# Gathers ahead of scatters in an expert layer, position tables made a layer earlier, and a decoder mask added on VectorE

### Which function is being tuned?

```python
# layer 0, feed-forward: top 2 of 8 experts with a capacity, F = 512
y = x + sum_k p_k * (gelu(xn @ w_gate[e_k]) @ w_down[e_k])    # tokens over the capacity are dropped
# layer 2, self-attention: 16 heads, causal
logd = -log(1 + decay[h] * distance)                         # decay = softplus(decay_raw)
p = softmax(q k^T * scale + logd)
# layer 2, cross-attention: a whole decoder block, 16 heads of 64
sim = where(mask, -max, q k^T * scale); o = softmax(sim) @ v  # self, then context, then fc1, gelu, fc2
```

### What was edited?

In `dispatched` every expert has its own gather buffer (in the normalised rows and their transpose), all gathers are issued before the first scatter, and results overwrite the gathered rows. The one-hot rows are built eight at a time, the product `ids` moves from GpSimd to VectorE, and the rank matmuls of the first choice start before the second choice is known. The position tables are made in `experts` of layer 1, mostly on ScalarE, with a logarithm and an Exp where `alw` was a reciprocal. In the decoder the queries are prescaled with a minus sign; VectorE adds the mask, keeps the sum in `prob` and takes its minimum in one pass; Exp runs in place with scale -1; the weighted values come at the end of a pair's turn. Branches for a routing that no layer uses are deleted.

```diff
 # dispatched
-        xg = [sb(f"xg{i}", [P, PER, D]) for i in range(XG)]
+        xg = [xn[:, e, :, :] for e in range(NC)] + [xnT[:, e, :].rearrange("p (t d) -> p t d", d=D) for e in range(E - NC)]
-        y = [sb(f"y{i}", [P, PER, D]) for i in range(2)]
+        y = xg
...
-            for e in range(XG):
+            for e in range(E):
                 gather(e)
...
             for e in range(E):
                 scatter(e)
-                if e + XG < E:
-                    gather(e + XG)
...
+            dve.wait_ge(high_done, 1)
+            dve.tensor_tensor(ids[:, :, 1, :], high_hot[:, :, :], kt_id[:, :].unsqueeze(2).to_broadcast([P, NK, SLOT_TILES]),
+                              ALU.mult).then_inc(ids_tile, 1)
             dve.wait_ge(iota_bf, 1)
-            for k in range(NK):
-                dve.tensor_scalar(low_hot[:, k, :], row_iota[:, :], low[:, k:k + 1], None, ALU.is_equal).then_inc(hot, 1)
+            for k in range(0, NK, HOT):
+                dve.tensor_tensor(low_hot[:, k:k + HOT, :], row_iota[:, :].unsqueeze(1).to_broadcast([P, HOT, P]),
+                                  low[:, k:k + HOT].unsqueeze(2).to_broadcast([P, HOT, P]), ALU.is_equal).then_inc(hot, 1)
...
+            pe.wait_ge(masks, 1)
+            pe.matmul(tp[:, 0:NT * E], tri[:, :], mask_bf[:, 0:NT, :].rearrange("p t e -> p (t e)"), start=True, stop=False)
+            earlier(0, NT, NK)
+            earlier(0, 1, NT)
+            for i in range(1, NT):
+                earlier(i, i + 1, NK)
             pe.wait_ge(masks, 2)
...
 # experts of layer 1, ScalarE
+            if decay_raw is not None:
+                decays()
+                position_logs(range(4))
             for c in range(NC):
                 act.wait_ge(xnT_psum.sem, xnT_psum.at(c))
                 act.activation(xnT[:, c, :], t_banks[c][:, :], ACT.Copy).then_inc(xnT_done.sem, 1)
+            if decay_raw is not None:
+                position_logs(range(4, H))
             act.wait_ge(rdy, 1)
...
+            if decay_raw is not None:
+                position_factors()
 # attention of layer 2, VectorE
-                if alibi:
-                    distances()
-                    position_biases()
                 for h in range(H):
                     maximum(0, 0, h)
-                    if alibi:
-                        factor(h)
 # decoder
-                    dve.tensor_reduce(negm[:, k % 2, j, :], s1[bank(h)][:, :].rearrange("p (t c) -> p t c", t=TPB), AX.X, ALU.max,
-                                      negate=True).then_inc(max_done.sem, 1)
+                    for t in range(TPB):
+
+                        m = dve.tensor_tensor_reduce(out=prob[:, k % 4, j, t, :], in0=s1[bank(h)][:, t * S:(t + 1) * S], in1=mb[:, i, :], scale=1.0,
+                                                     scalar=3e38, op0=ALU.add, op1=ALU.min, accum_out=negm[:, k % 2, j, t:t + 1])
+                    m.then_inc(max_done.sem, 1)
...
-                    m = act.activation(prob[:, k % 4, j, t, :], s1[bank(h)][:, t * S:(t + 1) * S], ACT.Exp, bias=negm[:, k % 2, j, t:t + 1],
+                    m = act.activation(prob[:, k % 4, j, t, :], prob[:, k % 4, j, t, :], ACT.Exp, bias=negm[:, k % 2, j, t:t + 1], scale=-1.0,
...
-                    pe.wait_ge(exp_done.sem, exp_done.at(p, before(2 * k + j) + 1))
+                    pe.wait_ge(max_done.sem, max_done.at(p, before(2 * k + j) + 1))
...
-                    pe.matmul(banks[j][:, :].rearrange("p (t n) -> p t n", t=TPB), neg[rows, :],
-                              mb[rows, i, :].unsqueeze(1).to_broadcast([WD, TPB, S]), start=True, stop=False, tile_position=(j * WD, 0))
```

More of the change, by code:

```diff
@@ L176, in attention @@
         if alibi:
[L178 to L185, removed]
+            al, alw = g.al, g.alw
         s1 = [ps(f"s1_{i}", [P, 512]) for i in range(2)]
@@ L393, in first @@
                 values(1, 1)
-                if alibi:
-                    pool.wait_ge(setup_a, 5)
-                    for h in range(H):
-                        pool.tensor_scalar(alw[:, h, :], logd[:, 1, :], decay[:, 1, h:h + 1], 1.0, ALU.mult, ALU.add).then_inc(setup_p, 1)
                 if full_mask is not None:
@@ L433, in _ @@
                 dve.tensor_scalar(kmb[:, :], kmi[:, :], 0.0, NEG, ALU.is_equal, ALU.mult).then_inc(setup_v, 1)
[L435 to L457, removed]
             def layer_norm(b):
@@ L634, in _ @@
             start(act, [xnT_done, exp_done, u_done, onT_done])
[L635 to L653, removed]
             def transposed(b):
@@ L879, with experts @@
 ROWS_OUT = 2 * B * S + P + E * CAPACITY
-def experts(nc, g, name, w, hidden, act_fn, glu, routing, biased=False, prefetch=()):
+def experts(nc, g, name, w, hidden, act_fn, glu, routing, biased=False, decay_raw=None, prefetch=()):
     F = hidden // P
@@ L928, in experts @@
         acc_done = count("acc_done", TPC * E)
[L929 to L934, removed]
         if routing == "choice":
@@ L941, in experts @@
             bm = sb("bm", [NE, NT, D])
+        if decay_raw is not None:
+            dist, logd = [g.cosq, g.cosk], [g.sinq, g.sink]
+            dmask = sb("dmask", [P, S])
+            decay = sb("decay", [P, 3, H])
+            dist_made, decay_act, decay_made, al_log, alw_log, alw_made, al_made = (
+                sem(n) for n in ("dist_made", "decay_act", "decay_made", "al_log", "alw_log", "alw_made", "al_made"))
         block = ctx.enter_context(nc.Block())
@@ L958, in _ @@
         def _(pool):
[L959 to L963, removed]
+            if decay_raw is not None:
+                pool.iota(dist[0][:, :], pattern=[[-1, S]], base=P, channel_multiplier=1,
+                          allow_small_or_imprecise_dtypes=True).then_inc(dist_made, 1)
+                pool.iota(dist[1][:, :], pattern=[[1, S]], base=0, channel_multiplier=-1,
+                          allow_small_or_imprecise_dtypes=True).then_inc(dist_made, 1)
+                pool.wait_ge(dist_made, 2)
+                pool.tensor_scalar(dmask[:, :], dist[0][:, :], 0.0, NEG, ALU.is_lt, ALU.mult).then_inc(dist_made, 1)
+                pool.wait_ge(dist_made, 3)
+                for k in range(2):
+                    pool.tensor_scalar(dist[k][:, :], dist[k][:, :], 0.0, None, ALU.max).then_inc(dist_made, 1)
+                pool.wait_ge(g.loaded["l2a"], 16 * g.n_loads["l2a"])
+                pool.tensor_scalar(decay[:, 1, :], decay_raw[:, :], 0.0, None, ALU.max).then_inc(decay_made, 1)
+                pool.wait_ge(decay_act, 3)
+                pool.wait_ge(decay_made, 1)
+                pool.tensor_tensor(decay[:, 2, :], decay[:, 1, :], decay[:, 0, :], ALU.add).then_inc(decay_made, 1)
             pool.wait_ge(ln, NC + NT + 1)
@@ L967, in _ @@
                 pool.tensor_tensor(rstd[:, tiles], var_eps[:, tiles], g.half[:, 0:TPC], ALU.pow).then_inc(rstd_done, 1)
+            if decay_raw is not None:
+                for hd in range(H):
+                    pool.wait_ge(al_log, hd + 1)
+                    pool.tensor_tensor(g.al[:, hd, :], dmask[:, :], g.al[:, hd, :], ALU.subtract).then_inc(al_made, 1)
+                pool.wait_ge(al_made, H)
         @block.vector
@@ L1028, in _ @@
                 step(dve.reduce_sum(best[:, 2, :], t3[:, :, :], axis=AX.X))
-            elif routing in ("pair", "capacity"):
+            elif routing == "pair":
                 step(dve.tensor_scalar(best[:, 2, :], wt[:, 1, :], 1.0, None, ALU.add))
@@ L1120, in _, with decays, position_logs, position_factors @@
             act.wait_ge(g.loaded[name], 16 * g.n_loads[name])
+            def decays():
+                act.wait_ge(g.loaded["l2a"], 16 * g.n_loads["l2a"])
+                act.activation(decay[:, 0, :], decay_raw[:, :], ACT.Abs).then_inc(decay_act, 1)
+                act.wait_ge(decay_act, 1)
+                act.activation(decay[:, 0, :], decay[:, 0, :], ACT.Exp, scale=-1.0).then_inc(decay_act, 1)
+                act.wait_ge(decay_act, 2)
+                act.activation(decay[:, 0, :], decay[:, 0, :], ACT.Ln, bias=1.0).then_inc(decay_act, 1)
+                act.wait_ge(dist_made, 5)
+                for k in range(2):
+                    act.activation(logd[k][:, :], dist[k][:, :], ACT.Ln, bias=1.0).then_inc(decay_act, 1)
+                act.wait_ge(decay_act, 5)
+                act.wait_ge(decay_made, 2)
+            def position_logs(heads):
+                for hd in heads:
+                    act.activation(g.al[:, hd, :], logd[0][:, :], ACT.Ln, bias=1.0, scale=decay[:, 2, hd:hd + 1]).then_inc(al_log, 1)
+            def position_factors():
+                for hd in range(H):
+                    act.activation(g.alw[:, hd, :], logd[1][:, :], ACT.Ln, bias=1.0, scale=decay[:, 2, hd:hd + 1]).then_inc(alw_log, 1)
+                act.wait_ge(alw_log, H)
+                act.activation(g.alw[:, :, :], g.alw[:, :, :], ACT.Exp, scale=-1.0).then_inc(alw_made, 1)
+            if decay_raw is not None:
+                decays()
+                position_logs(range(4))
```

(75 more changed lines are left out.)

66 lines of the change are left out of this document (13 added, 53 removed).

### What does the profiler show before the change?

The page is one execution under the profiler, slowest core; times in us unless marked ns, Lnnn a source line. Parts: engine busy times, 40 slices in busy tenths (PEclk is TensorE's granted clock), DMA queues, the critical chain, the costliest instruction groups (busy, mean ns, idle before and its releaser), DMA issues. The chain is left out here.

```text
span 2900.7 us, 53145 instructions
## 1 busy us (share of the span) xinstructions
PE 2310.0 (80%) x17981; PEld 1630.3 (56%) x17981; DVE 1697.6 (59%) x5550; ACT 1108.5 (38%) x2699; POOL 575.8 (20%) x723
## 2 busy tenths in 40 slices
PE   5758454678689699277699999999977688699898
PEld 3537333466366466155466666666655466366565
DVE  3437501666575544877466766676654676576344
ACT  3425210134255122133365656556532244244322
POOL 2122243100000000255622222222210000222000
PEclk8669677799799799599899999999997799799899
DMA  5010111421231000222000000000001131332000
GB/s 199 0 32 1 44 30 55 131 62 49 60 88 44 1 0 7 52 59 58 21 1 3 3 2 5 1 3 3 1 28 42 48 84 46 85 94 70 1 0 15
DMA packets 74694, 110.85 MB, mean 38 GB/s; under 512 B 11335, under 2 KB 54919, under 8 KB 72969
## 3 DMA queue, kind: packets, MB, share of 16 engines
q1 hardware_dynamic: 72430, 103.90, 13.1%
q0 software_dynamic: 2048, 4.20, 0.5%
HBM read 87.93 MB, written 22.18 MB: 38 GB/s over the span
## 5 line engine op out<-in xcount | busy, mean ns | idle before, releaser
L2659 ACT ACTIVATE l2x_prob<-l2x_s,l2x_negm 128x256 f32<-128x256 f32 x512 | 239.3, 478 | 253.5 <-DVE l2x_negm L2563 253.4
L2563 DVE TENSOR_REDUCE l2x_negm<-l2x_s 128x2 f32<-128x512 f32 x256 | 164.3, 684 | 188.7 <-PE l2x_s L2778 188.7
L2439 POOL TENSOR_TENSOR l2x_prob<-l2x_prob,l2x_rz 128x512 f32<-128x512 f32 x128 | 133.8, 1045 | 409.2 <-DVE l2x_rz L2557 409.2
L2574 DVE TENSOR_SCALAR l2x_probT<-l2x_pt 128x512 f32<-128x512 f32 x256 | 164.1, 682 | 1.4 <-PE l2x_pt L2791 1.3
L2802 PE MATMUL l2x_ob<-l2x_probT,l2x_va 128*64 128x256 f32 x1024 | 138.8, 392 | 0.0
L2791 PE MATMUL l2x_pt<-ident,l2x_prob 128*128 128x128 f32 x1024 | 132.9, 273 | 1.3 <-DVE l2x_probT L2574 1.2
L2778 PE MATMUL l2x_s<-l2x_qk 64*128 64x256 f32 x1024 | 132.4, 378 | 0.0
L2791 PEld LDWEIGHTS l2x_pt<-ident,l2x_prob 128*128 128x128 f32 x1024 | 119.6, 141 | 16.0 <-issue 3.5
L1172 PE MATMUL l1f_ub<-l1f_xnT,area_b 128*128 (+1 forms) x256 | 118.9, 608 | 1.4 <-DVE l1f_h L1096 1.4
L1172 PE MATMUL l3f_ub<-l3f_xnT,area_a 128*128 (+1 forms) x256 | 118.3, 606 | 0.7 <-DVE l3f_h L1096 0.7
L681 ACT ACTIVATE l3x_prob<-l3x_s 128x512 f32<-128x512 f32 x128 | 76.4, 597 | 99.5 <-PE l3x_s L734 98.5
(11 more groups left out here) (741 smaller groups left out, 6257.3 us busy)
## 6 DMA issues: line engine op xcount, KB each, us to landing
stack<-qk_parts SPq DMA_DIRECT2D x80, 288.0 KB
stack<-qk_parts SPq DMA_DIRECT2D x240, 96.0 KB
stack<-in_zeros SPq DMA_DIRECT2D x4, 896.0 KB
qk_parts<-l1a_parts SPq DMA_DIRECT2D x48, 64.0 KB, 2.0
qk_parts<-l1x_parts SPq DMA_DIRECT2D x48, 64.0 KB, 2.0
qk_parts<-l2a_parts SPq DMA_DIRECT2D x48, 64.0 KB, 2.0
area_a<-in_L_ffn_W SPq DMA_DIRECT2D x3, 1024.0 KB, 7.0
qk_parts<-l3a_parts SPq DMA_DIRECT2D x48, 64.0 KB, 2.0
```

Source lines behind the costliest of these rows:

```text
L2439: pool.tensor_tensor(prob[:, k % 4, 1, :, :], prob[:, k % 4, 1, :, :], rz[:, k % 2, 1, :].unsqueeze(2).to_broadcast([P, TPB, S]), ALU.mult ...
L2563: dve.tensor_reduce(negm[:, k % 2, j, :], s1[bank(h)][:, :].rearrange("p (t c) -> p t c", t=TPB), AX.X, ALU.max, negate=True).then_inc(max ...
L2574: dve.tensor_scalar(probT[:, k % 2, j, :, :].rearrange("p t n -> p (t n)"), pt[j][:, :], 1.0, None, ALU.mult).then_inc(pt_done.sem, 1)
L2659: m = act.activation(prob[:, k % 4, j, t, :], s1[bank(h)][:, t * S:(t + 1) * S], ACT.Exp, bias=negm[:, k % 2, j, t:t + 1], accum_out=rowsu ...
```

### How long did it take before?

| | |
|---|---|
| median of 3 runs | 2905.69 us (2897.7 to 2908.6) |
| profiled execution: its own time, its span | 2902.39 us, 2900.7 us |
| mean granted TensorE clock, share of full | 0.891 |
| busy TensorE, VectorE, ScalarE, GpSimd | 2310.0, 1697.6, 1108.5, 575.8 us |
| TensorE busy from 1700 to 2130 us (decoder) | 425.89 of 430.00 us, granted clock 1.00 |
| first and last matmul of the decoder's scores start at | 1449.2, 2135.0 us |

### Did it help?

The kernel now needs 3.7% less time.

The kernel now takes 2793.51 us (median of four runs, 2792.26 to 2800.3) beside 2903.74 us of the kernel before (four runs, 2897.7 to 2908.6): a ratio of 0.9626, 95% interval 0.9601 to 0.9651, or 110 us less. The profiled execution of after took 2800.3 us, the longest of its four, so the traces show a little less: spans of 2900.7 and 2798.6 us, 102.1 us apart.

A forecast was written before the change was run, and what follows sets the result against it. Three stages, each bound differently: gathers behind scatters, table-making between maxima, and an always busy TensorE in the decoder. Savings 55 + 34 - 5 + 29 + 3 = 116 us gave 2790 us, range 2765 to 2822.

The forecast's parts named there:

- first expert layer: First expert layer: GpSimd's 64 transfers in two unbroken runs end not before 437 instead of 494.51, plus routing 2 us; 55 us off.
- tables: attention of layer 2: Attention of layer 2: with position tables ready only the maxima stay, ending near 1190 instead of 1224.94; about 34 us off.
- tables: second expert layer: Second expert layer: making the tables costs ScalarE logarithms and a wide Exp, mostly under top-k selection; 5 us charged.
- the 46 us of TensorE's waits: First expert layer: TensorE stands still for gathers issued behind scatters, 9.06 us in one row, five of eight experts; about 46 us.
- Decoder mask: Decoder, TensorE always busy: dropping the mask matmuls saves 0.23 us in each of 128 pairs, 29 us.
- Which it has idle: Decoder: VectorE gets four fused passes for two reductions, some 0.3 us a pair, said to fit in its idle time.
- Decoder start: Start of the decoder: one prescale fewer, 3 us off.
- The other side: Decoder: fused passes and in-place Exp become the bound, one microsecond more a pair, 128 us; kernel 2925 us; slower given 0.02.

### Why was the prediction right in total, and where it was not?

The forecast was 2790 us, 116 us less; the kernel takes 2793.51 us. The direction and the main cause were right. That the total came within 4 us is luck: the decoder's share was wrong by 27 us, and the other parts hid it: the expert layer gave 5.5 us more than forecast, the second expert layer cost 2.8 us less, the tables 1.8 us and the unchanged stages 3.1 us more, and the medians differ by 8 us more than the two profiled executions.

| part, us | forecast | measured in the traces |
|---|---|---|
| first expert layer | -55 | -60.5 |
| tables: attention of layer 2 | -34 | -35.8 |
| tables: second expert layer | +5 | +2.2 |
| decoder: mask and start | -32 | -4.9 |
| all else | 0 | -3.1 |
| sum | -116 | -102.1 (medians -110.2) |

**Main cause: all gathers ahead of all scatters in GpSimd's program, 57.0 us.** With only that order undone, and everything else of the change kept, the first expert layer went from 128.9 back to 185.9 us (189.4 before), with TensorE's wait of 9.06 us for gathered rows at its old size. The forecast's reasons held: TensorE stood still for gathers (58.5 us before, 12.4 after), and afterwards 64 transfers in an unbroken run set the end (81 us forecast, 80.8 measured). Its term was 5.5 us too small. GpSimd's run by itself gave 57.5 us (138.3 to 80.8 for 64 transfers), and with the earlier routing the first gather came 2.9 us sooner; I leaned towards the 46 us of TensorE's waits. Those waits were not all that their removal gave back: the matmuls behind them ran at a mean granted clock of 0.63 and run at 1.00 now, so TensorE's busy time in the stage fell by 14.4 us as well. With the order undone GpSimd stood 9.31 us ahead of a scatter, for the result that it writes out, and the gathers behind it in its program went out only then. The Trainium skill's page "DMA: Bandwidth & Descriptors", section "SWDGE vs HWDGE vs iDMA", says that only one software queue is allocated. The profile agrees: it lists one software queue, with 4.20 MB, before and after. But the 9.31 us stand ahead of the issue, on GpSimd itself, so no run here shows that the number of queues matters.

**Position tables: right.** Between the start of the attention of layer 2 and the hand-over of its first maxima 34.5 us fell away, against 34. With the tables moved and nothing else it was 34.9 us. What they cost the second expert layer was put too high, at 5 us: it grew by 2.2 us, and by 0.3 us with the tables moved alone, both within the 3 us by which this layer differs between kernels of the same code. ScalarE's 15 us of logarithms and Exp lie under the routing.

**Decoder mask: the step that failed is "0.23 us from their start to that of the scores, in 128 pairs, 29 us".** It took the distance between the start of a pair's mask matmuls and that of its scores for what would be saved. Three things were wrong with it. (A turn below goes from one pair's scores to the next pair's; copies of the same decoder code differ by up to 2.1 us over the whole stretch of 128 pairs.)

First, the size. With the mask matmuls simply left out, and nothing in their place, the stretch from first to last scores fell from 685.8 to 673.2 us: 12.6 us, 0.12 us in most turns. The 0.23 us between two starts was not what the matmul cost: without it the scores themselves take 1.06 us to the next projection and not 0.95, so 0.11 us moved from the mask matmul to them. Why was not isolated. One explanation fits: in both cases the matmuls ahead of this group work on all 128 rows, and the mask and the scores on tiles of 64, so the change of tile shape, which met the mask first, now meets the scores.

Second, the replacement was not free. "Which it has idle" was said of VectorE and is true: four fused passes of a pair take 1.46 us from first start to last end, where two reductions took 1.29, in a turn of 4 us or more. But with the mask on VectorE and the weighted values where they stood before, the scores' stretch took 684.6 us, so 11.4 us of the 12.6 were gone again. Against the kernel with the mask left out, thirty turns grew, and TensorE's waits for copies that ScalarE makes grew from 4.2 to 14.4 us. Fused passes and Exp were not tried apart, but the two traces say where the delay arises. From the start of a pair's scores to the end of its last maximum it went from 2.45 to 2.78 us, to the end of its last Exp from 4.31 to 4.69 us (medians). So 0.32 of 0.38 us come with VectorE: its passes are 0.17 us longer together and start 0.15 us later behind the scores, where the code now has a semaphore increment. The rest comes with the Exp (499 ns out of SBUF, 478 out of PSUM).

Third, the forecast had no term for the move of the weighted values to the end of the turn, and that move is the decoder's gain. On the kernel before, alone and with the mask matmul kept, it took the stretch from 685.8 to 679.4 us in one run; the whole change has 678.9. A turn with other matmuls in it pays 0.20 us less for them (5.19 to 4.99 us, 6.12 to 5.92), and one without them stays at 4.13. Changes of tile shape would fit here too: with the weighted values (64 columns) between full-size matmuls a turn has one change more, and without other matmuls the two orders are the same. The Trainium skill's page "TensorEngine Tiling (Array Packing)", section "Key Properties", says that a change of tiling mode drains TensorE. It gives no time for it, and no run changed the tile shape alone, so this cause of the 0.11 and the 0.20 us is argued and not shown. Other turns grow by the move (that of the seventh pair of each eight 5.41 to 5.87, that with the hidden layer of fc1 6.06 to 6.52), as TensorE meets ScalarE's copies earlier; so only 6.4 us remain.

**Decoder start.** 3 us less were forecast, for one prescaling of weights fewer ahead of it; around the scores the stage grew by 2.0 us, and the first scores came 13.8 us into it, not 12.7. The first normalised rows did come sooner (TensorE transposes them 2.9 us into the stage, not 6.7). But GpSimd now converts the whole mask there, 5.37 us, and the two VectorE instructions beside it, which write the second rows, take 5.56 us where they took 0.75. That the one slows the other is read from their times and not tested.

**The other side.** The way to 2925 us, the fused passes and the Exp in place as the decoder's bound, did not come. It was half right: they did cost, through VectorE's maxima and ScalarE's copies, some 11 us and not 128.

### What carries over to other kernels?

Look for what stands behind a wait in an engine's program: a gather behind a scatter goes out only when the result to be scattered is there, that wait holds up a later expert, and buffers don't help until the order is changed. A small matmul's price is not the distance between its start and the next one's; leave it out and see, since the next may inherit part of it. And when work moves to an engine that has time, ask what else that engine's consumers deliver to the one that bounds.

### What was not expected of the hardware?

- In otherwise equal turns, full-size matmuls of a decoder turn cost 1.06 us (5.19 less 4.13) on one side of the weighted values, and 0.86 us (4.99 less 4.13) on the other.
- The same 32 matmuls of an expert took 5.81 us behind 9.06 us of idleness and 3.74 us in a fed engine, at mean granted clocks of 0.63 and 1.00.
- Stages with the same code took different times. l3a, the self-attention of layer 3, was 203.6 to 206.8 us in the three kernels that make the position tables at the old place, and 193.7 to 196.9 in the four that make them earlier. l3x, its cross-attention, was 229.8 to 231.0 us in the four with the old first expert layer, and 236.0 to 237.6 in the three with the new one. The traces show where: in each of the three long l3a VectorE stands 8.0 to 8.9 us ahead of a normalisation instruction, and in each of the three long l3x 6.1 to 7.3 us in two pauses, for nothing that the trace names; the other kernels have no such pause there. Transfers of the DMA queues that the page calls "instruction" fall into these pauses (in before 8 KB each at 2390.48 and 2394.89 us, and VectorE goes on at 2396.79). That VectorE waits for code there is a guess that no run tested.
